# Loading the weights later in the load stage of a row-column attention kernel

**Trace summary.** The page is one execution under the profiler, slowest core; times in us unless marked ns, Lnnn a source line. Parts: engine busy times, 40 slices in busy tenths (PEclk is TensorE's granted clock), DMA queues, the critical chain, the costliest instruction groups (busy, mean ns, idle before and its releaser), DMA issues.

```text
span 542.0 us, 16054 instructions
## 1 busy us (share of the span) xinstructions
PE 503.0 (93%) x6346; PEld 393.7 (73%) x6346; DVE 392.2 (72%) x1056; ACT 275.5 (51%) x574; POOL 190.6 (35%) x236
## 2 busy tenths in 40 slices
PE   7669997999999999999899999995999979999995
PEld 5558754555555555555699988895999979998884
DVE  2879988888888888887566686652676744677763
ACT  4568577779999999974222110031655631211000
POOL 3003347658877777772200000022566540000000
PEclk9999999999999999999899999997999979999999
DMA  8999022664777766998989999999979566987997
GB/s 328 377 418 378 2 114 92 206 214 140 231 233 234 235 221 209 225 226 151 243 207 292 312 337 315 350 287 342 283 264 331 196 167 199 323 274 264 252 244 207
DMA packets 186271, 134.44 MB, mean 248 GB/s; under 512 B 168992, under 2 KB 170848, under 8 KB 186208
## 3 DMA queue, kind: packets, MB, share of 16 engines
q1 hardware_dynamic: 153664, 120.88, 71.2%
q10 hardware_dynamic: 32544, 12.68, 9.6%
HBM read 76.92 MB, written 56.62 MB: 246 GB/s over the span
## 4 chain that ended last, share of the span: by engine, by line
PE 78%; DVE 8%; DMA 6%; ACT 3%; POOL 2%; issue 1%; SPq 0%; DVEq 0%; POOLq 0%; ACTq 0%
PE PS L1217 25%; PE PS L1225 13%; PE PS L1312 11%; PE PS L1316 6%; DMA EXTRA<-in_x 5%; DVE EXTRA L773 5%; PE PS L1347 3%; PE PS L1348 3%; PE PS L1351 3%; PE PS L1349 3%; PE PS L1350 3%; POOL EXTRA L505 1%; DMA EXTRA<-xt_scratch 1%; PE PS L1178 1%; PE PS L1190 1%
## 5 line engine op out<-in xcount | busy, mean ns | idle before, releaser
L1217 PE MATMUL PS<-WP,EXTRA 128*128 128x384 f16 (+1 forms) x1152 | 160.0, 289 | 6.5 <-DMA EXTRA<-xt_scratch 5.8
L1217 PEld LDWEIGHTS PS<-WP,EXTRA 128*128 128x128 f16 x1152 | 98.5, 99 | 50.5 <-issue 24.5
L505 POOL TENSOR_TENSOR EXTRA<-BIG,EXTRA 128x512 f16<-128x512 f32 x69 | 83.6, 1213 | 31.9 <-ACT EXTRA L604 24.2
L545 POOL TENSOR_TENSOR BIG<-EXTRA,BIG 128x384 f32 x48 | 43.8, 914 | 134.9 <-ACT BIG L715 131.7
L1225 PE MATMUL PS<-WP,EXTRA 64*128 64x384 f16 (+1 forms) x1152 | 83.6, 286 | 0.0
L1225 PEld LDWEIGHTS PS<-WP,EXTRA 64*128 64x128 f16 x1152 | 48.0, 95 | 29.4 <-issue 17.3
L511 POOL TENSOR_TENSOR BIG<-EXTRA,BIG 128x192 f16<-128x192 f32 x96 | 53.8, 560 | 35.7 <-ACT BIG L658 35.7
L722 ACT CAST BIG<-PS 128x384 f32 (+1 forms) x48 | 23.0, 480 | 78.4 <-PE PS L1225 69.2
L1312 PE MATMUL PS<-BIG,EXTRA 128*128 128x128 f16 x960 | 62.1, 219 | 0.3
L1312 PEld LDWEIGHTS PS<-BIG,EXTRA 128*128 128x128 f16 x960 | 53.8, 98 | 4.8 <-issue 0.5
L773 DVE BATCH_NORM_STATS2 EXTRA<-BIG 128x6 f32<-128x512 f32 x72 | 43.9, 679 | 14.5 <-ACT BIG L559 14.5
(11 more groups left out here) (189 smaller groups left out, 930.3 us busy)
## 6 DMA issues: line engine op xcount, KB each, us to landing
EXTRA<-in_x SPq DMA_DIRECT2D x24, 768.0 KB, 10.2
xt_scratch<-EXTRA SPq DMA_DIRECT2D x24, 768.0 KB, 3.7
BIG<-v_scratch SPq DMA_DIRECT2D x48, 384.0 KB, 5.2
EXTRA<-xt_scratch SPq DMA_DIRECT2D x24, 768.0 KB, 5.9
v_scratch<-EXTRA SPq DMA_DIRECT2D x32, 384.0 KB, 3.9
EXTRA<-in_x SPq DMA_DIRECT2D x24, 384.0 KB, 5.0
BIG<-in_x SPq DMA_DIRECT2D x24, 384.0 KB, 6.5
out_x<-BIG ACTq DMA_DIRECT2D x18, 384.0 KB, 6.0
```

The lines of the kernel that those rows point to most:

```text
L505: pool.tensor_tensor(tt[:, t, 1, :].rearrange("p (q n) -> p q n", n=P), raw(c, t), tt[:, t, 0, :].rearrange("p (q n) -> p q n", n=P), ALU. ...
L1217: ins = mm(outs[a], xt[:, t, s, q * P:(q + 1) * P], WP[:, t, w, wc], start=first and j == 0, stop=last and j == 2, skip_group_check=True)
```

**Old kernel.**

- time, median of 3 runs (lowest to highest): 540.41 us (537.84 to 541.54)
- the profiled execution: time, span: 543.76 us, 542.0 us
- busy share of the span: TensorE, VectorE, ScalarE, GpSimd: 93%, 72%, 51%, 35%
- 0 to 10 us: VectorE busy, DMA share, GB/s: 0.46 us, 0.83, 303
- 10 to 20 us: 9.41 us, 1.03, 393
- 20 to 30 us: 6.91 us, 1.04, 379
- 30 to 40 us: 8.63 us, 1.02, 417
- 40 to 50 us: 9.93 us, 1.02, 415
- 50 to 60 us: 10.00 us, 0.34, 129
- longest wait of GpSimd up to 120 us: line 495, for the scales: 44.1 us

**Reference program.**

```python
x_n = group_norm(x, 32 groups over R, C and 6 channels each)   # no affine part
msa = transpose(x_n, (0, 2, 1, 3))
Qs, Ks = msa[:, :, 0] @ Wq_s / sqrt(D), msa @ Wk_s       # score weights, row 0
sw = softmax(mask(Qs @ Ks), over the 128 rows)
Q = (x_n @ Wq) * 0.17677669529663687 / sqrt(C) * sw         # projection weights
K, V = x_n @ Wk, x_n @ Wv
attn = softmax(mask(sum over rows and D of Q K))
out = x + attn @ V
```

**Modification.** The projection weights are issued by ScalarE's queue after the copies of chunks 7, 9 and 11 instead of ahead of the loop and after chunk 5; the score weights go behind chunks 12 and 13 and row 0 behind chunk 15 instead of 6, 7 and 9. The maxima move from chunk 11 to 17, their transpose from 13 to 19, the diagonal from 13 to 19, the broadcast from 16 to 22 and the scales from 16 to 21. ScalarE scales the score weights after its last copy. TensorE's transposes of Wk_s wait for all five scalings instead of any two, and 40 fillers instead of 58 follow them.

```diff
 # SyncE
-                if c in (NSLOT, NSLOT + 1):
-                    k, w = ((0, wqs), (1, wks))[c - NSLOT]
+                if c in (2 * NSLOT, 2 * NSLOT + 1):
+                    k, w = ((0, wqs), (1, wks))[c - 2 * NSLOT]
...
-                if c == NSLOT + 3:
+                if c == 2 * NSLOT + 3:
                     sp.dma_start(X0[:, 0, :], xs[0, 0:P, :]).then_inc(s_params, 16)
...
 # ScalarE
-            load_weight(0, wq)
-            load_weight(1, wk)
             for c in range(NCH):
                 copy_raw(c)
-                if c == 5:
-                    load_weight(2, wv)
+                if c in (7, 9, 11):
+                    k = (c - 7) // 2
+                    load_weight(k, (wq, wk, wv)[k])
...
-                if c in (18, 19):
-                    k = c - 18
-                    act.wait_ge(s_rv, 1)
-                    nc.scalar.mul(WS[:, k, :, :], WS[:, k, :, :], rv5[:, 3 + k:4 + k]).then_inc(s_wsc, 1)
+            act.wait_ge(s_rv, 1)
+            for k in range(2):
+                nc.scalar.mul(WS[:, k, :, :], WS[:, k, :, :], rv5[:, 3 + k:4 + k]).then_inc(s_wsc, 1)
             for j in range(len(W_PARTS)):
                 split_weight(j)
 # VectorE
-                if c == 11:
+                if c == 17:
                     dve.wait_ge(s_wld, 16 * N_WEIGHTS)
...
-                if c == 13:
+                if c == 19:
                     dve.wait_ge(s_wmaxT, 1)
...
-                if c == 16:
+                if c == 21:
                     dve.wait_ge(s_wb, 1)
...
 # TensorE
-                if c == 13:
+                if c == 19:
                     pe.wait_ge(s_wmax, 1)
...
-                if c == 14:
+                if c == 20:
                     pe.wait_ge(s_sh, 1)
                     pe.wait_ge(s_params, 16 * N_PARAMS)
...
-                if c == 16:
+                if c == 22:
                     pe.wait_ge(s_wd, 1)
...
-            pe.wait_ge(s_wsc, 2)
+            pe.wait_ge(s_wsc, 5)
...
             pe.wait_ge(s_raw, NCH)
-            keep_awake(58)
+            keep_awake(40)
             pe.wait_ge(s_st, 1)
             add_groups(S12P, 6).then_inc(s_mm, 1)
```

**Estimate beforehand.** The load stage was taken to be bound by late scales, then GpSimd's scalings, transposes, fillers and group sums on TensorE: +3.9 us, nothing given back, so 544.2 us, range 540.0 to 548.0.

**After the run.** Change in run time: +0.58%.

The changed kernel takes 543.41 us (median of 20 runs, 539.7 to 548.92); the kernel before, in 20 runs beside it, 541.07 us. The ratio is 1.0058, with a 95% interval of 1.0035 to 1.0082: slower by 0.58%, 3.1 us. The profiled execution of the changed kernel took 542.21 us (span 540.5), that of the kernel before 543.76 us.

What follows compares the result with a forecast made beforehand.

Steps and rivals of the forecast that it cites:

- Direction and path: Load stage: later scales delay GpSimd's scalings, TensorE's transposes and fillers, then the group sums; +3.9 us in all.
- the loads only trade idle time: Loading of x: DMA stays full with the same bytes; early chunks arrive sooner, last chunk still lands near 54.95 us.
- Scales, scalings and statistics: Load stage: scales near 58.6 us instead of 49.2, GpSimd's 5.14 us until about 63.8, VectorE's statistics end near 62.2.
- Transposes and fillers: TensorE after all five scalings: six transposes 1.0 us, then 40 fillers at 0.112 us each, 4.5 us.
- the loss of clock: TensorE idle before the fillers could lose clock, adding up to some 4 us; named as a possibility only.
- Group sums: TensorE adds the groups (0.4 us) near 69.7 us instead of 65.1; VectorE's next step slips from 65.88 to about 69.8.
- Nothing later gives back: After the load stage: the whole +3.9 us was said to reach the end of the kernel.

**Why the prediction was right, and where it was not.**

The main cause of the measured outcome: the later scales put a wait for GpSimd's scalings (5.85 us, to 65.33) and then 40 fillers (5.63 us) into TensorE's queue ahead of the group sums, which so start at 72.31 us, when their input had been ready since 67.27. Taking out the 40 fillers alone brought the ratio to the kernel before from 1.0058 to 0.9998; letting the transposes of Wk_s wait for ScalarE's two scalings alone, to 0.9979. With only the weight and row loads put back where they were, the slowdown stayed (1.0113), and 70 more fillers in the kernel before, with no change to the weights at all, gave 1.0072.

- *Direction and path.* The prediction named this chain, scales, GpSimd, transposes, fillers, group sums, and forecast 544.2 us, 3.9 us more than before; 543.41 us were measured, a ratio worth 3.1 us (1.9 to 4.4). It held that the loads only trade idle time, because the DMA engines are full: VectorE gained 2.7 us of busy time from 20 to 30 us and lost 2.4 us from 30 to 40 us, at DMA shares of 1.03 and 1.05.
- *Scales, scalings and statistics.* Forecast: scales near 58.6 us, GpSimd 5.14 us, the statistics' end near 62.2 us. Measured: 59.84, 5.14 and 63.6; in four variants of the change that also take the scales after chunk 21 the scales came at 58.0 to 58.4 and the statistics ended at 61.7 to 62.1, as forecast. The changed kernel's trace is the late one, with a granted clock of 0.75 from 30 to 40 us, where the four variants had 1.00: 36 transposes of x took 6.63 us there, against 1.53 us for 12 at the full clock.
- *Transposes and fillers: the mis-sized term.* They were priced at 1.0 and 4.5 us, from rows in which TensorE had been kept busy. Behind a wait of 5.85 us they took 1.5 (65.33 to 66.84) and 5.63 us, since the granted clock had fallen to 0.50, the 1.2 GHz level. The prediction had the loss of clock as a possibility and left it out of the sum. Cut to 40, the fillers of the kernel before took 4.54 us, with no such wait ahead; those of the change took 6.61 us with the loads put back (behind a wait of 6.18 us) and 7.09 us with the transposes waiting for ScalarE alone (behind 2.54 us). The Trainium skill, "TensorE: Matmul & The Clock Gate", section "Part 1: The HAM clock gate", describes the half rate as the default state, from which activity releases the engine; the stretches of this trace agree, 1.00 before the wait, 0.50 at its end, 1.00 again from 70 us on, behind fillers.
- *Group sums.* So VectorE's step that reads them came at 72.78 us where 69.8 was forecast: a shift of 6.9 us instead of 3.9. Of the 3 us between, 1.5 are the late scales of this trace (scalings ended at 65.28 us, forecast 63.8), and 1.6 the transposes and fillers at the lower clock. With the loads put back the scalings ended at 63.8 us, as forecast, and the step still came at 72.33: there the clock alone made the difference.
- *"Nothing later gives back": the step that failed.* In the traces of the two kernels 6.7 us were still there when the second stage began (309.0 to 315.7), and the ratio leaves 3.1 us at the end. Not all of the 6.9 was the change's: its trace had the slow stretch named above, and a second trace of the kernel before (with 40 fillers) had that step at 67.17 instead of 65.88. But a pure delay of 6.5 us in the kernel before cost 3.9 us (2.1 to 5.7), so part of a delay is given back behind the load stage. A return of some 3 us, an estimate from the ratios, fits every kernel here: where that step came up to 2.9 us later than in the trace of the kernel before, the kernel was not measurably slower; 6.9 us cost 3.1 us in the change, and 6.5 us cost 3.9 us with 70 more fillers and 6.1 us (3.3 to 8.9) with the loads put back. The likely place is the wait for reloaded x at the half change, but that is not shown. TensorE waited there 2.8 us (change without fillers) and 2.9 us (kernel before, 40 fillers) where it came at 370.2 and 371.2 us, and 0.3 us or less for these data in the three traces in which it came at about 373.8 us or later (transposes waiting for ScalarE alone, the change itself, loads put back). The three other traces are of longer executions: in the kernel before (543.76 us) TensorE came at 368.4 us and waited 5.76 us, in the change with transposes waiting for ScalarE alone and no fillers (546.67 us) it came at 373.4 and waited 4.22, and in the kernel before with 70 more fillers (551.15 us) it came at 375.9 and waited 5.74. These last two got their data only at 377.6 and 381.7 us, where the others that waited had theirs at 373.0 to 374.2. So the 5.76 us of the kernel before and none in the changed kernel are no measure of the change. No run took the reload away.

That the total came so near was in part luck: two errors went against each other, a chain that was 3 us longer in the trace than its sum, and a return of some 3 us that was ruled out.

**What to carry to other kernels.**

An engine that works through its program in order makes everything behind a wait pay for it: before a producer is moved later, look at what stands behind its first consumer in that engine's queue, not only at when the consumer's own result is needed (here the transposes had time, the group sums behind them had none). One semaphore that counts two producers makes the faster one's consumer wait for the slower: a count of its own took away the slowdown (1.0058 to 0.9979). Work put in only to keep TensorE's clock up should be sized against the wait in front of it: behind a wait it ran at the low clock here (40 fillers in 5.63 to 7.09 us instead of 4.54) and delayed what it was to protect. And before a delay is carried to the end of the sum, look in the trace for later waits that it could shorten: the trace of the kernel before had one of 5.76 us on TensorE, the likely place of the return here, though this was not shown.

**What the runs showed of the hardware.**

Small VectorE steps with two inputs from SBUF got slower beside GpSimd's subtractions of the weight lows, which run from 65.82 to 69.85 us in the changed kernel: a tensor_tensor on 128x6 took 0.56 us (at 66.01 us) against 0.17 in the kernel before, where GpSimd was idle then, one on 128x1 took 0.87 against 0.15, while the tensor_scalar steps around it stayed at 0.15. The changed kernel, then the kernel before:

```profile
67.55 0.15 DVE L820 TENSOR_SCALAR small<-small 128x1 f32<-128x1 f32 x1
67.62 0.87 DVE L821 TENSOR_TENSOR small<-small 128x1 f32<-128x1 f32 x1
68.53 0.15 DVE L822 TENSOR_SCALAR small<-small 128x1 f32<-128x1 f32 x1
```

```profile
64.15 0.17 DVE L816 TENSOR_TENSOR small<-small,S12P 128x6 f32<-128x6 f32 x1
...
65.07 0.15 DVE L823 TENSOR_TENSOR small<-small 128x1 f32<-128x1 f32 x1
```

The Trainium skill, "SBUF — State Buffer", section "Who interferes with whom", says that a VectorE instruction with two SBUF inputs contends with a GpSimd instruction that reads SBUF, and that one with at most one SBUF input, outside the modes that use both port pairs, does not; the three rows of the changed kernel agree. Not every such step was slower: the square of a 128x144 tile (one tile read as both inputs) took 0.30 us at 64.70 us beside GpSimd's scalings, and 0.30 in the kernel before at 62.83 us, with GpSimd idle. With the 40 fillers taken out of the change, these steps are what VectorE does until 67.90 us, though the group sums were done by 66.22; in the changed kernel they are hidden behind TensorE.

With the 40 fillers taken out, the granted clock stayed at 0.50 from 60 to 70 us, and the kernel was not measurably slower than the one before (0.9998). TensorE's speed counts for little in this stretch: its first matmuls on normalised data began 3.14 us after VectorE's step that reads the group sums (71.04 and 67.90 us), against 2.85 us at the full clock in the kernel before (68.73 and 65.88).
